# SP's loop written out, two casts moved from VectorE to ScalarE, and one unit's delay in a Mamba block with routed experts

## The chip, the cores and the metric

The kernel runs on one core of a Trainium2 chip. The metric is the device time of one execution in microseconds. Before the change three runs gave 630.09, 630.14 and 632.28, median 630.14.

## The reference

Input x is 8 sequences of 512 tokens of 128 numbers. One layer of two parts, each with a residual and a layer norm:

```
xz = x @ W_in.T                      # 256 inner channels and 256 gate channels
x_conv = silu(depthwise conv of 4 taps over time + b)
dt, B, C = x_conv @ W_xproj.T        # 1, 16 and 16 numbers per token
delta = softplus(dt @ W_dt.T + b_dt)
h[t] = exp(delta*A) * h[t-1] + delta*B*x_conv      # 16 states per channel
y = sum over states of C*h, + D*x_conv, times silu(z)
x = layernorm(x + y @ W_out.T)
e = the best of 8 experts by x @ Wr; w = softmax over the best two, its first
x = layernorm(x + w * (gelu(x @ W1[e]) @ W2[e]))
```

## The kernel before, in words

The eight sequences are eight batches, numbered 0 to 7. A batch is cut into 16 units (NU): unit i takes one half of the 256 channels (i % 2) and a pair of the 16 states. The tiles are 128 channels by 512 steps of time, twice for the pair. For each unit:

- TensorE makes the input of the recurrence in `UB` from the turned u (`uT`) and diagonals of B (`make_ub`, L588), two PSUM banks of it in turn;
- ScalarE makes the decay `da` = exp(delta*A) (`decay`, L904, two halves, four buffers);
- VectorE runs the recurrence as two scans into `hs` (`scan`, L1122);
- GpSimd multiplies by C, `hc` = `hs` * `csb` (`times_c`, L1407);
- TensorE turns `hc` and sums it over the states in `Y` (`y_sum`, L603), four units behind (YLAG).

TensorE's program is written in slots. Slot i sums the y of unit i-4, makes UB of unit i+1, and then does what else stands at i. Beside the units run the stages of the next batch (projections, convolution, softplus, `u` = delta * x_conv and its turn by `turn_u`, L560) and of the batch before (turn and gate of y, output projection `out_proj` L568 into `CB`, residual `add_residual` L1135, statistics L1142 to L1149, the root on GpSimd in `norm` L1422 to L1428, `normalize` on ScalarE L916). The numbers at the head of the file say at which unit each stands on its engine: PE_UT1 the turn of the second half of u, DVE_RES the residual, DVE_STAT the statistics, POOL_NORM the root. Each engine works strictly in the order of its own program, and semaphores tie the engines together. A turn into `CB` waits until the residual has read `CB`.

Batches 0, 1, 6 and 7 are written out in every engine's program; 2 to 5 are two rounds of a loop over pairs, in `sequences` (L366). Batch 7 has a body of its own, `last_body`: it routes the tokens of the first six batches meanwhile (`turn_tokens` L743, `logits` L750, `choose`). At its unit 1 VectorE writes the tokens' numbers into the rows of `x1` (`token_numbers`, L1189) and the tile numbers as floats into `tno` (`tile_shares`, L1194), and fills `share` (L1195, L1197); the integer tile numbers come from an iota on GpSimd (L1442) at the start of batch 7.

SP issues all transfers of this part. `spread_c` (L448) loads the C rows of a pair of units into `csb`, of which there are two; `load_tokens` (L415) loads the tokens of the next batch, and waits for the residual of the batch before the running one. After the batches the tokens are sorted by expert in DRAM and go through the experts in 39 tiles of 128 tokens.

Of the kernel before, what the change touches and what calls it, by code (L numbers as in the profile page):

```python
# [11 lines left out]
B, L, DM = 8, 512, 128  # L12
# [28 lines left out]
PE_CONV1 = 9  # L41
PE_OUT = 11
PE_UT0 = 12
PE_UT1 = 13
ACT_UT = 0
ACT_SKIP = 2
ACT_DT = 4
# [11 lines left out]
GATE_AT = 8  # L59
DVE_LOG = 4  # L60
DVE_DELTA = 8
DVE_RES = 12
DVE_STAT = 13
POOL_U = 8
POOL_NORM = 14
SP_B_OUT = 4
SP_DIAG0 = 5
SP_DIAG1 = 1
# [7 lines left out]
LAST_STAT = 13  # L76
LAST_NORM = 14
LAST_NORM_IN = 4
STAGE = 4
XW = DM + 2  # L80
NTOK = NT * P
# [37 lines left out]
class Tile:  # L119

    def __init__(self, ring, base):
        self.n = RING * ring + base
        self.const = isinstance(self.n, int)
        self.k, self.turn = base % RING, ring + base // RING
        self.s = base % STAGE
        self.sturn = RING // STAGE * ring + base // STAGE

# [8 lines left out]
def build(nc, x, xT, winN, winzT, conv_w, conv_b, wxT, w_dt, b_dt, a_log, d_skip, woutT, wr, w1, w2, out):  # L137
    ctx = ExitStack()
    with ctx:
        def sb(name, shape, dt=F32):  # L140
            return ctx.enter_context(nc.sbuf_tensor(name, shape, dt))
# [4 lines left out]
        def sem(name):  # L146
            return ctx.enter_context(nc.semaphore(name))
# [47 lines left out]
        x1 = sb("x1", [P, NT, XW])  # L195
# [9 lines left out]
        room = hs[:, :, :, :].rearrange("p a h t -> p (a h t)")  # L205
        rows_at, turned_at, res_at = 0, RING * XW, RING * XW + STAGE * P
        xs_sb = room[:, rows_at:turned_at].rearrange("p (i c) -> p i c", c=XW)
# [37 lines left out]
        past, tno, share = per_tile_row(u), per_tile_row(ex), per_tile_row(sq[:, 0, :, :])  # L245
        tnoi = per_tile_row(relu).bitcast(mybir.dt.int32)
        expf = sb("expf", [1, NSL])
        exps = sb("exps", [1, NSL], mybir.dt.int32)
        wtop = sb("wtop", [P, NT])
        st2 = sb("st2", [P, STAGE, 6])  # L250
        mv2 = sb("mv2", [P, STAGE, 2])
        ve2 = sb("ve2", [P, STAGE])
        rs2 = sb("rs2", [P, STAGE])
        num = sb("num", [P, RING], mybir.dt.uint32)
        toki = sb("toki", [P, NT], mybir.dt.int32)
# [49 lines left out]
        s_z = sem("z_ready")  # L305
# [27 lines left out]
        s_tok = sem("numbers_in_rows")  # L333
        s_iot = sem("index_patterns")
        s_tri = sem("route_constants")
        s_tn = sem("tile_numbers")
        s_sh = sem("tile_shares")
# [28 lines left out]
        def sequences(eng, body, last):  # L366

            body(Batch(0, 0))
            body(Batch(0, 1))
            with eng.Fori(1, B // 2 - 1) as pair:  # L370
                body(Batch(pair, 0))
                body(Batch(pair, 1))
            body(Batch(0, B - 2))
            last(Batch(0, B - 1))
# [13 lines left out]
        def _(sp):  # L388
# [93 lines left out]
                    if p == SP_DIAG1:  # L482
                        diag_in(b, 1)

            sequences(sp, body, last_body)
            sp.wait_ge(s_ub, B * NU)
            sp.dma_start(w1_sb.rearrange("p (e h) -> p e h", e=NE), w1).then_inc(s_we, 16)
            sp.wait_ge(s_hc, B * NU)
# [21 lines left out]
        def _(pe):  # L510
# [45 lines left out]
            def turn_u(b, h, bank):  # L556

                pe.wait_ge(s_u, NH * b.n + h + 1)
                for j in range(TT):
                    last = nc.tensor.transpose(bank[:, j * P:(j + 1) * P], u[:, h, j * P:(j + 1) * P], ident[:, :])  # L560
                last.then_inc(s_ut, 1)
# [108 lines left out]
            def body(b):  # L670
                nb, n2 = b.step(1), b.step(2)
                for i in range(NU):
# [30 lines left out]
                    if i == PE_UT0:  # L703
# [4 lines left out]
                        turn_u(nb, 0, PJ)  # L708
                    if i == PE_UT1:
                        if b.first:  # L710
# [109 lines left out]
        def _(act):  # L820
# [76 lines left out]
            def decay(b, i):  # L897
                p, h = divmod(i, 2)
                n = b.unit(i)
                if i == 0:  # L900
                    act.wait_ge(s_dl, b.n + 1)
                for a in range(2):
                    wait(act, s_h, 2 * (n - NB4) + a + 1)
                    nc.scalar.activation(da[:, i % NB4, a, :], delta[:, b.par, h, :], ACT.Exp,  # L904
                                         scale=A[:, h, 2 * p + a:2 * p + a + 1]).then_inc(s_a, 1)
# [36 lines left out]
            def u_in(b, h):  # L942
                copy_u(b, h, (PJ, CB)[h][:, :])
# [60 lines left out]
            def exp_difference(part):  # L1004
                a, e = PARTS[part]
                act.wait_ge(s_dd, part + 1)
                nc.scalar.activation(wtop[:, a:e], m2[:, a:e], ACT.Exp).then_inc(s_ed, 1)

            def last_body(b):
                for s in range(NS):  # L1010
                    decay(b, s)
                    if s in (ACT_UT, ACT_UT + 1):
                        u_in(b, s - ACT_UT)
                    if s == ACT_SKIP:
                        skip(b)
                    if s == LAST_NORM_IN:
                        normalize(b.step(-2))
                    if s in (ACT_Y, ACT_Y + 1):
                        copy_y(b.step(-1), s - ACT_Y)
                    early_copies(NS + s)  # L1020
                    if s == NS - 1:
                        exp_difference(0)
                normalize(b.step(-1))
                for h in range(NH):
                    copy_y(b, h)
# [45 lines left out]
        def _(dve):  # L1071
# [88 lines left out]
            def body(b):  # L1160
                nb = b.step(1)
                post = not b.first
                for i in range(NU):
                    scan(b, i)
                    if i == GATE_AT and post:
                        gate(b.step(-1), 1 - b.buffer(GATE_AT))
                    if DVE_LOG <= i < DVE_LOG + 4:
                        log_step(nb, i - DVE_LOG)
                    if i == DVE_DELTA:
                        make_delta(nb)  # L1170
                    if i == DVE_RES and post:
                        add_residual(b.step(-1))
                    if i == DVE_STAT and post:
                        stats(b.step(-1))
                        mean_var(b.step(-1))
# [8 lines left out]

            AX = mybir.AxisListType.X

            def token_numbers():
                dve.wait_ge(s_z, 2 * B)
                nc.vector.tensor_copy(x1[:, :, DM + 1:DM + 2], toki[:, :].unsqueeze(2)).then_inc(s_tok, 1)  # L1189

            def tile_shares():

                dve.wait_ge(s_tn, 1)
                nc.vector.tensor_copy(tno, tnoi).then_inc(s_sh, 1)  # L1194
                nc.vector.memset(share, 1.0).then_inc(s_sh, 1)  # L1195
                dve.wait_ge(s_sh, 2)
                nc.vector.memset(share[:, :, NE - 1:NE], float(1 - NE)).then_inc(s_sh, 1)  # L1197
# [111 lines left out]
            def last_body(b):  # L1309
                for i in range(NU):  # L1310
                    scan(b, i)
                    if i == 1:
                        token_numbers()
                        tile_shares()
                    if i == GATE_AT:
                        gate(b.step(-1), 1 - b.buffer(GATE_AT))
                    if i == LAST_CHOOSE:
                        choose(0)
                    if i == NU - 1:
                        weigh(0)  # L1320
                    if i == LAST_RES:
                        add_residual(b.step(-1))
                    if i == LAST_STAT:
                        stats(b.step(-1))
                        mean_var(b.step(-1))
                place_early()
                gate(b, 1)
                add_residual(b, PJ)
                stats(b)
                mean_var(b)  # L1330
# [47 lines left out]
        def _(pool):  # L1378
# [51 lines left out]
            def body(b):  # L1430
                post = not b.first
                for i in range(NU):
                    times_c(b, i)
                    if i == POOL_U:
                        make_u(b.step(1))
                    if i == POOL_NORM and post:
                        norm(b.step(-1))
# [90 lines left out]
```

## Time and profile before

| | |
|---|---|
| profiled execution | 630.68 us |
| its span | 629.0 us |
| mean granted TensorE clock | 0.92 |
| TensorE busy | 528.3 us (84%) |
| VectorE busy | 449.4 us (71%) |
| ScalarE busy | 393.8 us (63%) |
| GpSimd busy | 453.0 us (72%) |

One execution is profiled. The span reaches from the first to the last instruction; the execution's own time is 1.7 us longer. Batches 2 to 7 lie between about 151 and 485 us, the sorting of tokens between 485 and 535, the experts from 535 to the end. In the rows, PE is TensorE, PEld its weight loads, DVE VectorE, ACT ScalarE and POOL GpSimd. "SPq" is an issue of the SP queue. A number in brackets at a row's end is the idle time of its engine just before, and what ended it.

### The profile page before, as it was taken

To read this page: it belongs to the slowest core of one execution; us is meant where nothing else is said; L and a number is where in the kernel's file an instruction comes from. 1 tells how busy PE (TensorE), PEld (TensorE's weight loads), DVE (VectorE), ACT (ScalarE), POOL (GpSimd) and SP (SyncE) were. 2 spreads that over 40 slices of the span, in tenths; PEclk is the share of its full clock that TensorE was granted. 3 is DMA by queue.
4 is the path that set the end of the run, shared out by engine and by line. 5 is a ranking of instruction groups with operands and counts; after the bars stand their busy time and mean duration, and the time that the engine had idled before them with its cause. 6 is when DMAs were issued, how large, how long until landed. Compare 5 with 4: busy or idle time off the path is not lost.

```text
span 629.0 us, 13118 instructions
## 1 busy us (share of the span) xinstructions
PE 528.3 (84%) x4523; PEld 423.0 (67%) x4524; DVE 449.4 (71%) x709; ACT 393.8 (63%) x625; POOL 453.0 (72%) x299
## 2 busy tenths in 40 slices
PE   7787998899999999599999999796977620899990
PEld 4346686677778768477867777685966510899990
DVE  2357885988998896579889898998589350266662
ACT  2879598468858967385897688564431011677750
POOL 1037883998987988578798879986557677188884
PEclk9998999999999999699999999997979555799996
DMA  7281488344333442413242424424114111222210
GB/s 224 93 339 65 140 193 197 103 148 134 142 132 90 169 138 86 137 68 139 84 168 77 157 91 150 153 90 159 43 68 168 34 47 56 48 72 70 68 46 6
DMA packets 38343, 72.12 MB, mean 115 GB/s; under 512 B 13438, under 2 KB 24066, under 8 KB 35984
## 3 DMA queue, kind: packets, MB, share of 16 engines
q1 hardware_dynamic: 36016, 67.13, 33.3%
q0 software_dynamic: 2272, 4.24, 2.1%
q8 instruction: 37, 0.61, 0.4%
q14 instruction: 18, 0.15, 0.1%
HBM read 61.84 MB, written 9.97 MB: 114 GB/s over the span
## 4 chain that ended last, share of the span: by engine, by line
PE 43%; POOL 15%; issue 14%; DVE 11%; ACT 10%; DMA 5%; SPq 1%; POOLq 0%; DVEq 0%; ACTq 0%
PE UB L588 13%; PE Y L603 10%; DVE hs L1122 6%; POOL out_dram L1479 6%; PE PJ L523 5%; DMA csb<-C_rows 4%; POOL hc L1407 4%; ACT da L904 3%; POOL sorted_tokens L1468 3%; PE CB L523 3%; PE CB L568 3%; ACT sq L871 2%; DVE sq L1105 1%; PE Y L598 1%; PE UB L786 1%
## 5 line engine op out<-in xcount | busy, mean ns | idle before, releaser
L1407 POOL TENSOR_TENSOR hc<-hs,csb 128x1024 f32<-128x1024 f32 x128 | 325.9, 2560 | 122.3 <-DMA csb<-C_rows 48.3
L1122 DVE TENSOR_TENSOR_SCAN hs<-da,UB 128x512 f32<-128x512 f32 x256 | 293.3, 1201 | 61.2 <-PE UB L588 57.1
L904 ACT ACTIVATE da<-delta,A 128x512 f32<-128x512 f32 x256 | 173.2, 717 | 59.3 <-DVE hs L1122 58.0
L588 PE MATMUL UB<-diagb,uT 64*128 64x128 f32 x2048 | 155.4, 291 | 15.6 <-DVE hs L1122 15.2
L588 PEld LDWEIGHTS UB<-diagb,uT 64*128 64x128 f32 x2048 | 129.9, 189 | 39.4 <-DVE hs L1122 20.9
L603 PE MATMUL Y<-ident,hc 128*128 128x128 f32 x1024 | 137.8, 279 | 12.4 <-POOL hc L1407 12.4
L603 PEld LDWEIGHTS Y<-ident,hc 128*128 128x128 f32 x1024 | 118.2, 144 | 38.0 <-issue 20.2
L1479 POOL DMA_INDIRECT out_dram<-hs,num x39 | 40.3, 1033 | 10.9 <-issue 8.7
L1344 DVE SCALAR_TENSOR_TENSOR hs<-Y,hs 128x128 f32<-128x128 f32 x39 | 13.7, 351 | 47.7 <-PE Y L795 39.3
L871 ACT ACTIVATE sq<-ex,logp 128x1024 f32<-128x1024 f32 x32 | 36.6, 1148 | 15.4 <-DVE sq L1105 15.1
L786 PE MATMUL UB<-hs,da 128*128 128x128 f32 x312 | 43.3, 284 | 0.0
L795 PE MATMUL Y<-w_sb,da 128*128 x312 | 40.9, 275 | 0.0
L1468 POOL DMA_INDIRECT sorted_tokens<-x,slot x32 | 31.2, 974 | 13.2 <-issue 12.9
L786 PEld LDWEIGHTS UB<-hs,da 128*128 128x128 f32 x312 | 40.0, 201 | 0.0
L795 PEld LDWEIGHTS Y<-w_sb,da 128*128 128x128 f32 x312 | 37.8, 192 | 0.0
L523 PE MATMUL PJ<-x,wconv 128*128 128x512 f32 (+1 forms) x64 | 33.7, 657 | 2.7 <-ACT zraw L939 2.7
L1048 ACT ACTIVATE da<-UB 128x512 f32<-128x512 f32 x39 | 23.3, 597 | 16.4 <-PE UB L786 16.4
L1488 POOL TENSOR_TENSOR rs<-ve,half_neg 128x1 f32<-128x1 f32 x39 | 22.5, 577 | 14.2 <-DVE ve L1357 13.0
L1038 ACT COPY da<-diagb 128x512 f32 x39 | 24.2, 619 | 11.9 <-DVE exps L1306 8.1
L1105 DVE SCALAR_TENSOR_TENSOR sq<-sq 128x1024 f32<-128x1024 f32 x24 | 28.9, 1202 | 0.5 <-ACT sq L871 0.3
L916 ACT ACTIVATE x<-rs,shifts,rstd 128x128 f32 (+1 forms) x32 | 13.1, 482 | 25.2 <-POOL shifts L1428 25.2
L774 PE MATMUL CB<-ident,hs 128*128 128x128 f32 x20 | 5.8, 289 | 26.0 <-DMA hs<-sorted_tokens 26.0
(183 smaller groups left out, 594.3 us busy)
## 6 DMA issues: line engine op xcount, KB each, us to landing
csb<-C_rows SPq DMA_DIRECT2D x64, 512.0 KB, 3.7
diagb<-B_diagonals SPq DMA_DIRECT2D x16, 1024.0 KB, 6.5
sorted_tokens<-zero SPq DMA_DIRECT2D x1, 2600.0 KB, 19.8
hs<-sorted_tokens SPq DMA_DIRECT2D x40, 65.0 KB, 1.8
B_diagonals<-sz SPq DMA_DIRECT2D x2, 1024.0 KB, 6.4
xtok<-in_x SPq DMA_DIRECT2D x8, 256.0 KB, 3.1
w_sb<-in_w SPq DMA_DIRECT2D x1, 2048.0 KB, 14.3
diagb<-in_w SPq DMA_DIRECT2D x1, 2048.0 KB, 7.6
```

The lines of the kernel that those rows point to most:

```text
L523: last = nc.tensor.matmul(bank, wconv[:, h, k, :], xflat[:, bass.ds(b.n * XS + k, L)], start=(k == 0), stop=(k == KC - 1))
L588: last = nc.tensor.matmul(token_rows(b.buffer(i), r, j), uT[rows, b.par, j, h, :], diagb[rows, g, j, :, at:at + 2], start=True, stop=True)
L603: last = nc.tensor.matmul(Y[:, h, j * P:(j + 1) * P], hc[:, i % NB4, a, j * P:(j + 1) * P], ident[:, :], is_transpose=True, start=False, s ...
L786: last = nc.tensor.matmul(hidden(j)[:, c * P:(c + 1) * P], w1_tile[:, j.s, c * P:(c + 1) * P], xsT[:, j.s, :], start=True, stop=True)
L795: last = nc.tensor.matmul(Y[:, j.k % 2, 0:DM], hidT[:, j.s, c * P:(c + 1) * P], w2_sb[:, c * DM:][:, bass.ds(e, DM)], start=(c == 0), stop ...
L871: nc.scalar.activation(sq[:, i % NSQ, :, :], ex[:, :, :], ACT.Square, bias=logp[:, i:i + 1]).then_inc(s_sq, 1)
L904: nc.scalar.activation(da[:, i % NB4, a, :], delta[:, b.par, h, :], ACT.Exp, scale=A[:, h, 2 * p + a:2 * p + a + 1]).then_inc(s_a, 1)
L1105: nc.vector.scalar_tensor_tensor(sq[:, i % NSQ, :, :], sq[:, i % NSQ, :, :], LOG_PQ[i][1], before, ALU.add, ALU.mult).then_inc(s_lg, 1)
L1122: nc.vector.tensor_tensor_scan(hs[:, i % NB4, a, :], da[:, i % NB4, a, :], UB[b.buffer(i)][:, :, :, a].rearrange("p j t -> p (j t)"), 0.0, ...
L1407: nc.gpsimd.tensor_tensor(hc[:, i % NB4, :, :], hs[:, i % NB4, :, :], csb[:, p % NCB, :, :], ALU.mult).then_inc(s_hc, 1)
L1468: nc.gpsimd.indirect_dma_start(xs_d, bass.IndirectOffsetOnAxis(ap=slot[:, t:t + 1], axis=0), x1[:, t, :], None).then_inc(s_sc, 16)
L1479: nc.gpsimd.indirect_dma_start(out, bass.IndirectOffsetOnAxis(ap=num[:, n % RING:n % RING + 1], axis=0), res[:, n % RING, :], None, bounds ...
```

## The change

Three things:

1. SP's program for the batches is a plain sequence of eight bodies and no longer uses `sequences`. The other engines keep their loop.
2. The two conversions of integer numbers to floats (`x1[..., DM+1]` and `tno`) stand in ScalarE's program behind the decay of unit 3 of batch 7, and no longer in VectorE's at unit 1. The semaphores stay the same, so VectorE's second fill of `share` now waits for ScalarE.
3. In batches 1 to 6 the residual stands behind the scan of unit 13 on VectorE (it was 12), the statistics behind 14 (13), the root behind the product of unit 15 on GpSimd (14), and in batches 0 to 6 the turn of u's second half in slot 14 of TensorE (13). In batch 7 these places stay.

```diff
-PE_UT1 = 13
+PE_UT1 = 14
...
-DVE_RES = 12
-DVE_STAT = 13
+DVE_RES = 13
+DVE_STAT = 14
...
-POOL_NORM = 14
+POOL_NORM = 15
...
+ACT_NUMBERS = 3
...
-            sequences(sp, body, last_body)
+            for n in range(B - 1):
+                body(Batch(0, n))
+            last_body(Batch(0, B - 1))
...
+            def token_numbers():
+                act.wait_ge(s_z, 2 * B)
+                nc.scalar.copy(x1[:, :, DM + 1:DM + 2].rearrange("p t c -> p (t c)"), toki[:, :]).then_inc(s_tok, 1)
+
+            def tile_numbers():
+                act.wait_ge(s_tn, 1)
+                nc.scalar.copy(tno, tnoi).then_inc(s_sh, 1)
+
             def last_body(b):
                 for s in range(NS):
                     decay(b, s)
+                    if s == ACT_NUMBERS:
+                        token_numbers()
+                        tile_numbers()
...
-            def token_numbers():
-                dve.wait_ge(s_z, 2 * B)
-                nc.vector.tensor_copy(x1[:, :, DM + 1:DM + 2], toki[:, :].unsqueeze(2)).then_inc(s_tok, 1)
-
             def tile_shares():
 
-                dve.wait_ge(s_tn, 1)
-                nc.vector.tensor_copy(tno, tnoi).then_inc(s_sh, 1)
                 nc.vector.memset(share, 1.0).then_inc(s_sh, 1)
                 dve.wait_ge(s_sh, 2)
                 nc.vector.memset(share[:, :, NE - 1:NE], float(1 - NE)).then_inc(s_sh, 1)
...
                     if i == 1:
-                        token_numbers()
                         tile_shares()
```

TensorE at the end of batch 1 (the lines are the same at the end of each batch), from the second half of the output projection on. Before:

```order
L568 MATMUL CB<-wout,yg 128x128 x4
L560 MATMUL PJ<-ident,u 128x128 x4
L603 MATMUL Y<-ident,hc 128x128 x8
L588 MATMUL UB<-diagb,uT 128x128 x8
L560 MATMUL CB<-ident,u 128x128 x4
L603 MATMUL Y<-ident,hc 128x128 x8
L588 MATMUL UB<-diagb,uT 128x128 x8
L603 MATMUL Y<-ident,hc 128x128 x8
L588 MATMUL UB<-diagb,uT 128x128 x8
```

and now (every line number of TensorE is three higher):

```order
L571 MATMUL CB<-wout,yg 128x128 x4
L563 MATMUL PJ<-ident,u 128x128 x4
L606 MATMUL Y<-ident,hc 128x128 x8
L591 MATMUL UB<-diagb,uT 128x128 x8
L606 MATMUL Y<-ident,hc 128x128 x8
L591 MATMUL UB<-diagb,uT 128x128 x8
L563 MATMUL CB<-ident,u 128x128 x4
L606 MATMUL Y<-ident,hc 128x128 x8
L591 MATMUL UB<-diagb,uT 128x128 x8
```

The turn of u's second half (CB<-ident,u) has moved from in front of the UB of unit 15 to behind it.

VectorE at the end of batch 6 and in the first units of batch 7: residual (rs), statistics (st, mv), the scans (hs), the casts and the fills of `share` (sq). Before:

```order
L1122 SCALAR_TENSOR_TENSOR hs<-da,UB 128x512 x8
L1135 TENSOR_TENSOR rs<-CB,xtok 128x512
L1122 SCALAR_TENSOR_TENSOR hs<-da,UB 128x512 x2
L1142 BN_STATS st<-rs 128x6 x4
L1147 MEMSET vare 128x4
L1149 BN_AGGR mv<-st 128x2 x4
L1122 SCALAR_TENSOR_TENSOR hs<-da,UB 128x512 x8
L1189 CAST x<-toki 128x32
L1194 CAST ex<-relu 1x624
L1195 MEMSET sq 1x624
L1197 MEMSET sq 1x39
L1122 SCALAR_TENSOR_TENSOR hs<-da,UB 128x512 x14
```

and now:

```order
L1136 SCALAR_TENSOR_TENSOR hs<-da,UB 128x512 x10
L1149 TENSOR_TENSOR rs<-CB,xtok 128x512
L1136 SCALAR_TENSOR_TENSOR hs<-da,UB 128x512 x2
L1156 BN_STATS st<-rs 128x6 x4
L1161 MEMSET vare 128x4
L1163 BN_AGGR mv<-st 128x2 x4
L1136 SCALAR_TENSOR_TENSOR hs<-da,UB 128x512 x6
L1203 MEMSET sq 1x624
L1205 MEMSET sq 1x39
L1136 SCALAR_TENSOR_TENSOR hs<-da,UB 128x512 x14
```

Residual and statistics stand two scan instructions later, that is one unit, so six instead of eight scans follow the statistics ahead of the numbers; the two casts are gone.

ScalarE in batch 7 from the skip term of unit 2 on (`cx` are copies of turned tokens, `x` the normalizing of batch 5, `yg` the copies of batch 6's y). Before:

```order
L838 ACTIVATE sq<-xc,dsk 128x512 x2
L1002 COPY cx<-PJ 128x512
L904 ACTIVATE da<-delta,A 128x512 x4
L916 ACTIVATE x<-rs,shifts,rstd 128x128 x4
L1002 COPY cx<-PJ 128x512
L904 ACTIVATE da<-delta,A 128x512 x2
L1002 COPY cx<-PJ 128x512
L904 ACTIVATE da<-delta,A 128x512 x2
L889 COPY yg<-Y 128x512
L904 ACTIVATE da<-delta,A 128x512 x2
L889 COPY yg<-Y 128x512
```

and now:

```order
L841 ACTIVATE sq<-xc,dsk 128x512 x2
L1005 COPY cx<-PJ 128x512
L907 ACTIVATE da<-delta,A 128x512 x2
L1014 CAST x<-toki 128x32
L1018 CAST ex<-relu 1x624
L907 ACTIVATE da<-delta,A 128x512 x2
L919 ACTIVATE x<-rs,shifts,rstd 128x128 x4
L1005 COPY cx<-PJ 128x512
L907 ACTIVATE da<-delta,A 128x512 x2
L1005 COPY cx<-PJ 128x512
L907 ACTIVATE da<-delta,A 128x512 x2
L892 COPY yg<-Y 128x512
```

The casts stand between the decays of units 3 and 4.

## Rows read from the trace of the kernel before

**Rows 1.** The page, part 4: the chain that ended last, by engine.

```profile
PE 43%; POOL 15%; issue 14%; DVE 11%; ACT 10%; DMA 5%; SPq 1%; POOLq 0%; DVEq 0%; ACTq 0%
```

**Rows 2.** Windows, batches 3 and 7: length, PE, PEld, DVE, ACT, POOL busy, clock.

```profile
204.00:257.00 53.00, 49.03 (x443) 37.40 (x441) 44.92 (x49) 40.98 (x61) 45.70 (x22) 0.99 0.37 127
425.00:485.00 60.00, 48.68 (x438) 43.15 (x436) 46.91 (x60) 20.46 (x37) 36.94 (x21) 0.86 0.31 110
```

**Rows 3.** Waits: engine line <- releaser, us in total, times, longest.

```profile
POOL hc L1407 <- DMA csb<-C_rows: 48.3, 2, 37.1
...
DVE rs L1135 <- PE CB L568: 10.6, 6, 1.9
```

**Rows 4.** Timeline, end of batch 2: start, us, engine, line, tiles, count, [idle before].

```profile
190.75 1.20 PE L588 MATMUL UB<-diagb,uT 64*128 64x128 f32 x16
...
193.26 0.69 DVE L1135 TENSOR_TENSOR rs<-CB,xtok 128x512 f32<-128x512 f32 x1 [1.94 <-PE CB L568]
...
195.41 0.66 PE L560 MATMUL CB<-ident,u 128*128 128x128 f32 x4
...
196.11 0.85 DVE L1142 BATCH_NORM_STATS2 st<-rs 128x6 f32<-128x128 f32 x4
...
196.85 0.56 ACT L895 COPY uT<-CB 128x512 f32<-128x512 f32 x1
...
197.29 8.97 DVE L1122 TENSOR_TENSOR_SCAN hs<-da,UB 128x512 f32<-128x512 f32 x8
...
199.65 1.19 PE L588 MATMUL UB<-diagb,uT 64*128 64x128 f32 x16 [0.56 <-DVE hs L1122]
...
200.26 1.32 ACT L838 ACTIVATE cx<-xc,dsk 128x512 f32<-128x512 f32 x2
...
201.87 1.19 PE L588 MATMUL UB<-diagb,uT 64*128 64x128 f32 x16
...
202.96 0.72 ACT L904 ACTIVATE da<-delta,A 128x512 f32<-128x512 f32 x1 [0.16 <-DVE hs L1122]
```

**Rows 5.** Timeline, slot 4 of batch 3.

```profile
214.41 0.66 PE L598 MATMUL Y<-ident,cx 128*128 128x128 f32 x4 [0.35 <-ACT yg L889]
```

**Rows 6.** Timeline, SP where its loop turns back.

```profile
247.22 0.34 SPq L415 DMA_DIRECT2D xtok<-in_x  x1
251.73 8.04 SPq L448 DMA_DIRECT2D csb<-C_rows  x2
```

**Rows 7.** Timeline, TensorE just behind its own loop-back.

```profile
260.06 1.97 PE L603 MATMUL Y<-ident,hc 128*128 128x128 f32 x8 [5.96 <-POOL hc L1407]
```

**Rows 8.** Timeline, units 0 to 4 of batch 7.

```profile
424.32 0.76 POOL L1442 IOTA relu<- 1x624 int32 x1
424.41 5.39 DVE L1189 CAST x<-toki 128x32 f32<-128x32 int32 x1
...
425.07 4.67 POOL L1407 TENSOR_TENSOR hc<-hs,csb 128x1024 f32<-128x1024 f32 x2
...
427.06 1.20 PE L588 MATMUL UB<-diagb,uT 64*128 64x128 f32 x16
...
430.18 0.58 DVE L1195 MEMSET sq<- 1x624 f32 x1
...
430.90 6.84 DVE L1122 TENSOR_TENSOR_SCAN hs<-da,UB 128x512 f32<-128x512 f32 x6
...
433.29 2.08 PE L588 MATMUL UB<-diagb,uT 64*128 64x128 f32 x16 [3.56 <-DVE hs L1122]
...
440.49 1.11 PE L598 MATMUL Y<-ident,sq 128*128 128x128 f32 x4 [2.38 <-ACT yg L889]
...
443.24 1.20 PE L588 MATMUL UB<-diagb,uT 64*128 64x128 f32 x16
```

**Rows 9.** Groups by line and form: a ScalarE copy between SBUF tiles.

```profile
L1038 ACT COPY da<-diagb 128x512 f32 x39 | 24.2, 619 | 11.9 <-DVE exps L1306 8.1 <-issue 1.2
```

**Rows 10.** Timeline: TensorE after a wait of 2.10 us.

```profile
106.64 1.09 PE L603 MATMUL Y<-ident,hc 128*128 128x128 f32 x8 [2.10 <-POOL hc L1407]
```

## The prediction

> **What bounds the kernel now.** I read the chain of waits by engine first: TensorE holds 43% of it, no other engine more than 15% [rows 1]. The windows then show two kinds of stretch [rows 2]. In the 53 us of batch 3 TensorE is busy for 49.0, VectorE for 44.9 and GpSimd for 45.7. In batch 7 nobody is full: TensorE is busy for 48.7 of 60 us, and its granted clock falls to 0.86 on average. So a batch in the middle is paced by TensorE, with short pieces where another engine is the late one, and batch 7 has holes. The waits list names one of the short pieces: the residual on VectorE waits for the output projection 6 times, 10.6 us together [rows 3]. The timeline of batch 7 names the hole: two casts on VectorE of 5 us and more [rows 8].
>
> The change touches both. The sum is made against the profiled execution, 630.68 us (span 629.0, with 1.7 around it); the median of the runs is 630.14, half a microsecond lower.
>
> **Part A: residual, statistics, root and turn one unit later, batches 1 to 6.** I redo the end of batch 2 with its own durations [rows 4].
>
> Before: the UB of unit 13 is ready at 190.75 + 1.20 = 191.95, but VectorE stands at the residual for 1.94 us, until 193.26, and its scan of unit 13 starts about 0.6 later, at 193.87. Statistics fill 196.11 to 197.29 (1.18). Four units of scans then take 8.97, so 2.24 each, and unit 15 ends at 197.29 + 4.48 = 201.8. TensorE's UB of the next batch's unit 1 needs that scan and starts at 201.87.
>
> Now: scan 13 from 192.0 to 194.3, the residual (0.6) to 194.9, its projection being long done. Scan 14 needs the UB of unit 14, which ended where the turn starts, at 195.41, and so runs from 195.5 to 197.7. Statistics to 198.9, scan 15 to 201.2. That is 0.6 us earlier. The wait of 1.94 is not saved whole: 0.1 to 0.2 in front of scan 13 and 0.6 in front of scan 14 come in its place, both for TensorE, which paces this piece.
>
> TensorE itself: it does the same work between 195.41 and the next batch's unit 1, only with the turn (0.66) behind UB 15 instead of in front of it. It had idled 0.56 at 199.65 and about 0.1 at 201.87, so it can be 0.65 earlier at most and 0.6 with the scans. The added wait: in slot 14 the turn of u's second half waits for the residual; behind it in TensorE's queue stand the y sum of unit 11 and the next batch's first UB. The residual is done at 194.9, and TensorE gets there at about 197.5, so the wait is hidden by 2.6 us.
>
> ScalarE: the copy of the turned half starts at 196.85 now and not before 198.2 then. Behind it stand two decays, the skip term and two decays: copy start to skip start is about 1.7 us (0.5 for the copy, 1.25 for a pair of decays), and the skip's start to the next free moment is 202.80 - 200.26 = 2.54 (the decay at 202.96 had waited 0.16). So ScalarE is free at 198.2 + 1.7 + 2.54 = 202.5 instead of 202.96 for that decay, 0.45 earlier. That is the smallest of the three, and it counts, because the softplus of the next batch follows and TensorE waits for this ScalarE chain in slot 4, by 0.35 us at 214.41 [rows 5]. I take 0.45 for each batch.
>
> GpSimd's root (1.8 us) now follows the product of unit 15 instead of holding it up; y is summed four units later, so this costs and gains nothing.
>
> Batches 1 to 5: 5 x 0.45 = 2.25 us. Batch 6 goes into part B as 0.5, because batch 7 starts without a softplus. The bounds: 0.65 a batch from TensorE's own idle time; below, -0.5 a batch if ScalarE's chain starts 1 us later than I worked out. Batch 0 has only the turn moved, and what follows is held by a transfer of C rows, on which GpSimd and then TensorE wait (2.10 us of it at 106.64 [rows 10]): nothing.
>
> **Part B: the casts leave VectorE.** The first cast is issued at 424.41, the second runs with it, and the next scan starts at 430.90: 6.5 us. The casts end when GpSimd's two products (425.07, 4.67 us) end, not after the time that their sizes would take [rows 8]. This trace agrees as to the casts, 5.39 us beside GpSimd; no row here shows a long memset beside it.
>
> What comes instead, with everything 0.5 earlier than before: scan of unit 1 ends at about 424.0 (it ended where the cast begins, minus 0.5). The fill of `share`, 0.58 at 430.18, to 424.6. Then VectorE waits for ScalarE: its decay of unit 3 ends at about 424.5, the token numbers take some 0.25, and the tile numbers need the iota (0.76, at 424.32 before, now about 423.7 behind the root) and about 0.71, from the 0.62 us of a copy of 512 numbers [rows 9] and a little for 624. So 425.5. The second fill, 0.1, and scan 2 starts at 425.7 instead of 430.90: 5.2 earlier. As bounds for the pair of casts on ScalarE I take 0.6 us (one copy of 512) and 5.4 (what one took on VectorE); the value is near the lower because the row is of the same engine.
>
> TensorE then: the UB of unit 3 at 427.06 moves to 426.5; with a turn and a y sum behind it the UB of unit 4 is reached at 429.2, and scan 2 is done at 427.9. So the wait of 3.56 is gone, and this UB starts at 429.2 instead of 433.29: 4.1 us. After that wait its 16 matmuls took 2.08 instead of 1.20: the granted clock had dropped to its lower level. At 440.49 it still is low, and at 443.24 high again [rows 8]. From 433.29 to 440.49 were 7.2 us, 2.38 of them waiting; the 4.8 of work go at 1.20/2.08 of the time, 2.8, so 2.0 gained. What is late next is the same ScalarE chain for the y copies, which again leaves TensorE waiting for some 2.4 us until 434.4. From 440.49 to 443.24 are 12 matmuls in 2.75 us; at the high clock 8 take 1.09 [rows 10], so 12 about 1.6: 1.2 gained, if the clock survives the 2.4 us. After 2.10 us it survived [rows 10], after 3.56 it did not; 2.4 is nearer to the first, so I count it.
>
> Part B: 4.1 + 2.0 + 1.2 = 7.3 us. From 443.24 on the order of work is the one of before.
>
> **Part C: SP without a loop.** In the trace SP has issued the tokens' load at 247.22 and its next load at 251.73, when GpSimd frees the buffer [rows 6]; the branch back lies in these 4.5 us and costs nothing. With part A the tokens' load comes about 1 us later and the next one 1.9 earlier, since scan 13 is earlier; the cover shrinks to 1.5, and then a branch might have shown. Without one nothing does. The jump that costs is TensorE's own, 5.96 us idle at 260.06 [rows 7], and it stays. So 0 us; bounds: 0.2 gained, and the loss of the last rival.
>
> Sum: 2.25 + 7.3 + 0 = 9.55; 630.68 - 9.55 = 621.1. The median will lie somewhat lower, as before; I say 621.0.
>
> **The rivals.**
> - *The batches give nothing.* ScalarE's chain starts late (its slack is only 0.45) or TensorE's pace swallows the 0.6 us. For it: TensorE's busy share in batch 3. Against it: its two idle pieces. Only part B is left, with the 0.5: 630.7 - 7.3 = 623.4.
> - *VectorE is still blocked at the fills.* If the fill of 624 numbers, or ScalarE's casts, must wait for GpSimd's products, scan 2 starts near 430.4 as before. For it: the casts. Against it: ScalarE's copies beside GpSimd elsewhere show no such stretch. Left are part A and the 0.5: 630.7 - 2.75 = 627.9.
> - *The clock drops at the 2.4 us wait.* Minus 1.2: 622.3. This lies within the forecast's own range.
> - *Slower: SP's longer program has to be fetched.* A straight program of eight bodies might stall where the loop's did not, at the price of the one fetch stall seen, 5.96 us [rows 7], in the loads of C rows that GpSimd needs. At one stall 627; from two on the change is no gain (633.0); in each of the four batches that were a loop, 645. Against it: batches 0, 1, 6 and 7 were straight on SP already and GpSimd waits for C rows only twice in the whole trace [rows 3], at the start and in batch 1.
>
> **Numbers.** Forecast (with the clock rival) 0.68; batches nothing 0.12; fills blocked 0.10; slower 0.05; more gained than worked out, as when the 2.4 us wait shrinks too (below 618), 0.05. The forecast's own range is 619 to 623.5. The range for 8 in 10 takes in both weaker gains: 618 to 628. About 0.5%, 3.2 us, is what a measurement can tell from no change. Faster by more than that (below 627.0): 0.68 + 0.12 + 0.05 and a little of the blocked case, 0.86. Within: 0.09. Slower: 0.05.
>
> **What would show it.** In the new trace: the residual without an idle time ahead of it and scan 13 right after its UB; batches 2 to 6 each beginning some 0.45 us nearer to the one before; the second fill of `share` about 1.1 us after the first and scan 2 behind it; no wait over 3 us on TensorE in units 2 to 4 of batch 7; its y sum of unit 0 about 6 us earlier and at the high clock. A fill of several us, a turn on which ScalarE's chain hangs by more than 1 us, or a GpSimd product waiting for C rows in batches 2 to 6 would show the sum wrong.

## The result, and the profile after

The changed kernel took 622.05 us (median of 4 runs, 619.67 to 623.92) against 630.43 beside it: a ratio of 0.986, 95% interval 0.982 to 0.990. Forecast were 621.0, between 618 and 628. The profiled execution took 623.92, the longest of the four, 6.8 us less than the profiled one of before, where the sum forecast 9.55.

The page of the changed kernel: span, busy time by engine, and the chain that ended last.

```profile
span 622.2 us, 13063 instructions
...
PE 528.3 (85%) x4523; PEld 423.6 (68%) x4524; DVE 444.4 (71%) x707; ACT 393.6 (63%) x627; POOL 453.6 (73%) x299
...
PE 47%; ACT 14%; POOL 12%; issue 12%; DVE 10%; DMA 4%; POOLq 0%; ACTq 0%; DVEq 0%; SPq 0%
```

Beside [rows 1], TensorE's share of the chain has risen from 43 to 47%. VectorE has lost 5 us of work (449.4 to 444.4), the two casts; ScalarE's busy time is the same within 0.2 us.

The timeline at the end of batch 2 of the changed kernel, in the columns of [rows 4]:

```profile
190.68 1.20 PE L591 MATMUL UB<-diagb,uT 64*128 64x128 f32 x16
...
192.03 2.33 DVE L1136 TENSOR_TENSOR_SCAN hs<-da,UB 128x512 f32<-128x512 f32 x2 [0.77 <-PE UB L591]
...
194.28 0.67 DVE L1149 TENSOR_TENSOR rs<-CB,xtok 128x512 f32<-128x512 f32 x1
...
195.55 2.33 DVE L1136 TENSOR_TENSOR_SCAN hs<-da,UB 128x512 f32<-128x512 f32 x2 [0.61 <-PE UB L591]
...
197.49 0.66 PE L563 MATMUL CB<-ident,u 128*128 128x128 f32 x4
...
198.18 0.59 ACT L898 COPY uT<-CB 128x512 f32<-128x512 f32 x1 [1.68 <-PE CB L563]
...
198.98 6.75 DVE L1136 TENSOR_TENSOR_SCAN hs<-da,UB 128x512 f32<-128x512 f32 x6
...
201.34 1.19 PE L591 MATMUL UB<-diagb,uT 64*128 64x128 f32 x16 [0.18 <-DVE hs L1136]
...
204.49 0.78 ACT L861 ACTIVATE ex<-PJ,bdt,wdt 128x512 f32<-128x512 f32 x1 [0.22 <-PE PJ L534]
```

The residual has no idle time in front of it; scan 13 starts at 192.03 instead of 193.87, and the UB of the next batch's unit 1 at 201.34 instead of 201.87. The waits of 0.77 and 0.61 in front of scans 13 and 14 are the ones that took the place of the 1.94. The copy of the turned half now waits (1.68 us), and nothing waits for it. The waits list of the changed kernel no longer has the residual behind `CB` that [rows 3] shows 6 times.

SP's queue at the same place: the tokens' load, and 1.9 us later the next load of C rows. It is 1.9 us at the end of batch 3 too, where [rows 6] had 4.5.

```profile
194.97 0.34 SPq L416 DMA_DIRECT2D xtok<-in_x  x1
...
196.85 7.22 SPq L449 DMA_DIRECT2D csb<-C_rows  x2
```

TensorE behind its own jump back, to be read beside [rows 7]:

```profile
258.16 1.97 PE L606 MATMUL Y<-ident,hc 128*128 128x128 f32 x8 [5.36 <-issue]
```

And batch 7, beside [rows 8]:

```profile
420.35 0.76 POOL L1449 IOTA relu<- 1x624 int32 x1
420.66 0.58 DVE L1203 MEMSET sq<- 1x624 f32 x1
420.83 0.24 ACT L1014 CAST x<-toki 128x32 f32<-128x32 int32 x1
...
421.09 9.31 POOL L1414 TENSOR_TENSOR hc<-hs,csb 128x1024 f32<-128x1024 f32 x4
421.14 0.71 ACT L1018 CAST ex<-relu 1x624 f32<-1x624 int32 x1
...
421.94 0.09 DVE L1205 MEMSET sq<- 1x39 f32 x1 [0.70 <-ACT ex L1018]
421.99 4.55 DVE L1136 TENSOR_TENSOR_SCAN hs<-da,UB 128x512 f32<-128x512 f32 x4
...
425.50 1.20 PE L591 MATMUL UB<-diagb,uT 64*128 64x128 f32 x16
...
430.56 1.11 PE L601 MATMUL Y<-ident,sq 128*128 128x128 f32 x4 [2.38 <-ACT yg L892]
...
433.31 2.08 PE L591 MATMUL UB<-diagb,uT 64*128 64x128 f32 x16
...
439.77 1.26 PE L591 MATMUL UB<-diagb,uT 64*128 64x128 f32 x16
```

The casts take 0.24 and 0.71 us on ScalarE beside GpSimd's products. VectorE fills `share` in 0.58 us beside the iota and waits 0.70 for ScalarE; its scan of unit 2 starts 1.33 us behind the start of the first fill. The UB of unit 4 (425.50) waits for nothing. Then comes the wait of 2.38 us for the y copies, as before, and behind it half speed: 16 matmuls in 2.08 us at 433.31, and the next UB only 6.46 us later. The windows of the changed kernel give the granted clock (the number behind POOL's) as 0.50, the lower level, for eight microseconds with TensorE nearly always busy; finer windows have it low from about 429.7, so within the wait, to 439.8:

```profile
430.50:434.50 4.00, 3.94 (x22) 3.61 (x24) 0.00 (x0) 1.71 (x4) 0.95 (x1) 0.50 0.34 131
434.50:438.50 4.00, 4.00 (x25) 3.78 (x22) 2.33 (x2) 0.00 (x0) 1.40 (x1) 0.50 0.00 0
```

To see where the time came from I took one instruction that every batch has, the first matmul of the skip term in slot 4, and the first of the output projection of batch 7, from both timelines. Gain is before minus after, and its growth belongs to the piece between two marks:

| mark | before | after | gain | piece | its share |
|---|---|---|---|---|---|
| batch 1, output projection | 135.77 | 136.10 | -0.33 | start to batch 1 | -0.33 |
| batch 2, slot 4 | 161.30 | 161.24 | 0.06 | end of batch 1 | 0.39 |
| batch 3, slot 4 | 214.41 | 213.89 | 0.52 | end of batch 2 | 0.46 |
| batch 4, slot 4 | 276.36 | 273.74 | 2.62 | end of batch 3, with the jump | 2.10 |
| batch 5, slot 4 | 329.46 | 326.38 | 3.08 | end of batch 4 | 0.46 |
| batch 6, slot 4 | 382.82 | 379.29 | 3.53 | end of batch 5 | 0.45 |
| batch 7, slot 4 | 440.49 | 430.56 | 9.93 | end of 6, units 0 to 3 of 7 | 6.40 |
| batch 7, output projection | 466.43 | 459.54 | 6.89 | units 4 to 11 of 7 | -3.04 |

The end of batch 3 divides by the timelines. The first UB of batch 4 no longer waits for VectorE; it stands 1.30 us earlier, 0.78 more than slot 4 of batch 3 did. The stall at the jump is 5.36 instead of 5.96, another 0.60. Behind it the clock was back at its upper level at 262.3, 4.1 us after the stall, where before it took until 265.8, 5.7 us after it; the 0.72 that is left fits this. The first UB of batch 4, before and now:

```profile
252.91 1.19 PE L588 MATMUL UB<-diagb,uT 64*128 64x128 f32 x16 [0.72 <-DVE hs L1122]
...
251.61 1.19 PE L591 MATMUL UB<-diagb,uT 64*128 64x128 f32 x16
```

Behind batch 7's output projection nothing changes: the last output projection stands at 6.91, and the span is 6.8 shorter.

### The profile page after: what moved, and what is told of

Its sections match the earlier page's. It is cut to its first block, busy times and chain, and to the rows that moved or that the text cites. A ratio compares the mean times of both kernels' runs of the same rounds, so it can differ in the third digit from the quotient of the medians.

```text
span 622.2 us, 13063 instructions
## 1 busy us (share of the span) xinstructions
PE 528.3 (85%) x4523; PEld 423.6 (68%) x4524; DVE 444.4 (71%) x707; ACT 393.6 (63%) x627; POOL 453.6 (73%) x299
## 4 chain that ended last, share of the span: by engine, by line
PE 47%; ACT 14%; POOL 12%; issue 12%; DVE 10%; DMA 4%; POOLq 0%; ACTq 0%; DVEq 0%; SPq 0%
PE UB L591 14%; PE Y L606 11%; POOL out_dram L1486 6%; DVE hs L1136 5%; PE PJ L526 5%; ACT da L907 5%; POOL sorted_tokens L1475 3%; PE CB L526 3%; DMA csb<-C_rows 3%; PE CB L571 3%; POOL hc L1414 2%; ACT sq L874 2%; PE PJ L534 2%; ACT relu L863 1%; DVE sq L1119 1%
```

## The experiments

The kernel before was run beside each set on the same chip; its medians there were 632.5, 634.9 and 631.1, so only the ratios compare between sets. A ratio of 0.001 is 0.63 us. Expectations written in microseconds are to be read against the kernel before of the same set.

| kernel | median us | ratio to before | interval |
|---|---|---|---|
| SP's program alone | 632.1 | 1.000 | 0.997 to 1.003 |
| the delay alone | 626.9 | 0.991 | 0.988 to 0.995 |
| the casts alone | 623.9 | 0.987 | 0.984 to 0.991 |
| changed, SP in its loop | 622.5 | 0.985 | 0.981 to 0.988 |
| changed, once more | 620.6 | 0.984 | 0.981 to 0.988 |
| changed, turn back in slot 13 | 621.4 | 0.985 | 0.982 to 0.988 |
| changed, token cast on VectorE | 624.8 | 0.989 | 0.986 to 0.993 |
| changed, 18 matmuls in the wait | 625.2 | 0.984 | 0.980 to 0.987 |
| changed, y copies sooner in batch 7 | 621.2 | 0.977 | 0.974 to 0.981 |
| changed, TensorE straight | 615.6 | 0.970 | 0.967 to 0.974 |
| both of these | 611.3 | 0.963 | 0.960 to 0.966 |
| and y copies sooner everywhere | 604.9 | 0.960 | 0.957 to 0.964 |

### One part at a time

SP's program written out, in the kernel before:

```diff
-            sequences(sp, body, last_body)
+            for n in range(B - 1):
+                body(Batch(0, n))
+            last_body(Batch(0, B - 1))
```

> The kernel before with SP's program alone written out. Theory (residual's order and casts make the whole gain, SP's loop hid in its waits): no change, 630 +- 1 us, TensorE's wait at its own loop-back still 5.4 to 6.0 us. Rival (SP's branch disturbed the others; without it TensorE's stall at batch 4 is shorter): 628 to 629 us, the wait 5.4 us or less.

Ratio 1.000, so SP's loop alone costs nothing that shows, with an interval of some 2 us on each side. TensorE's stall at its own jump was 6.47 us in this trace, longer than both sides had written down; the rival's shorter stall did not come.

The four numbers alone:

```diff
-PE_UT1 = 13
+PE_UT1 = 14
-DVE_RES = 12
-DVE_STAT = 13
+DVE_RES = 13
+DVE_STAT = 14
-POOL_NORM = 14
+POOL_NORM = 15
```

> The kernel before with the four places moved by one unit, SP in its loop, casts on VectorE. Theory: 0.44 us in each of the batch ends of 1, 2, 4, 5, and about 2.1 at the end of batch 3, where TensorE reaches its loop-back 0.8 us earlier and pays less for it: 3.9 us in all, 626.5. Rival A (the 2.1 at batch 3 is SP's missing branch): 2.7 us, 627.7. Rival B (with the shorter cover SP's own branch now shows): 628 or more, and a late load of C rows at the start of batch 4.

Ratio 0.991, between 3 and 8 us. The marks of its trace against those of before give 0.38 for the end of batch 1, 0.46 for 2, 0.75 for 3, 0.45 for 4 and 0.44 for 5. So the four plain batch ends repeat the changed kernel's numbers within 0.02, and the 2.10 at batch 3 does not repeat: the theory had that wrong. A late load of C rows (rival B) did not come. Rival A, that the rest of the 2.10 hangs on SP's missing branch, is not ruled out. With the residual later and SP in its loop, the end of batch 3 gave 0.75 here and 0.83 in the trace of the changed kernel with SP in its loop; in the six traces with SP straight it gave 1.07 to 2.10. That is one microsecond, which the times can't resolve.

The casts alone on ScalarE, places and SP as before:

> The kernel before with the two casts alone on ScalarE. Theory (the gain of the 6.5 us hole is partly given back because the wait of 2.4 us for the y copies drops TensorE's clock): batch 7 gains 3 to 3.5 us, 627 us, and in the trace the UB behind that wait takes 2.1 us for 16 matmuls. Rival (the clock falls there by chance or only with the earlier batches' timing): the full 7 us, 623.

Ratio 0.987, 623.9 us: about 8 us, the number of the rival. But the trace shows neither theory whole. Its gain in batch 7 is 5.7 us. The clock does fall behind the wait of 2.38 us, only later and for a shorter time: the 4 matmuls behind the wait run at the high clock, the next 8 and the UB's 16 do not, and the following UB is again at the high one. The timeline of TensorE in this kernel:

```profile
435.32 0.66 PE L599 MATMUL Y<-ident,sq 128*128 128x128 f32 x4 [2.38 <-ACT yg L890]
...
435.81 1.81 PE L604 MATMUL Y<-ident,hc 128*128 128x128 f32 x8
...
437.56 1.99 PE L589 MATMUL UB<-diagb,uT 64*128 64x128 f32 x16
...
441.83 1.20 PE L589 MATMUL UB<-diagb,uT 64*128 64x128 f32 x16
```

The two parts gave 0.009 and 0.013 and together 0.014 to 0.016, with intervals of 0.0035 on each side: their sum of 0.022 is more than was measured together. By the traces they add: between the output projections of batches 1 and 7 the delay alone gained 3.2 us and the casts alone 6.3, and the two traces of the changed kernel 7.2 and 9.7, the first of them with the long stretch of half speed.

The changed kernel with SP in its loop again (`sequences(sp, body, last_body)` for the three lines above):

> The changed kernel with SP back in its loop. Theory (SP costs nothing either way): the same as the changed kernel, 622 +- 1. Rival (the branch shows once the residual is later, since SP has only 1.9 us between the tokens' load and the next load of C rows): 1 to 6 us slower, with GpSimd waiting for C rows at the start of batch 2 or 4.

The same time as the changed kernel within the intervals, 0.985. SP has 1.7 us between the tokens' load and the next load there, against 1.9 without the loop, and no late C rows show, so the branch is hidden in it.

### The clock behind the wait

The changed kernel once more, for its own scatter:

> The changed kernel itself once more, as the neighbour of the other three on one chip. Both theories: ratio 0.985 +- 0.003 to the kernel before. Theory (after one and the same wait of 2.38 us in unit 4 of batch 7 TensorE's half speed lasts now about 3, now about 9 us, by chance): its profile may show either, and the runs scatter by some 3 us. Rival (the changed kernel always pays the 9 us there): its profile again shows 16 matmuls in 2.08 us at the UB of unit 5 and 6.4 us to the next UB.

Ratio 0.984, six runs from 618.5 to 624.3. Its trace has the same wait of 2.38 us at the same place, and half speed behind it for a shorter time. The windows of this second trace:

```profile
430.00:434.00 4.00, 4.00 (x29) 3.54 (x29) 0.00 (x0) 1.59 (x3) 1.07 (x1) 0.62 0.34 131
434.00:438.00 4.00, 4.00 (x43) 3.70 (x42) 2.78 (x3) 0.00 (x0) 2.74 (x2) 1.00 0.00 0
```

The granted clock is 0.62 on average in the first 4 us and full in the next 4, where the first trace had eight at 0.50. Batch 7 gains 6.3 us here instead of 3.4. The theory holds: what differs is how long the half speed lasts, not whether it comes. Ten traces have this wait. In six of them the granted clock was at its upper level ahead of it (both of the changed kernel, the casts alone, SP in its loop, the turn in slot 13, TensorE straight), and in all six it fell, for 3 to 4 us in five and for about 9 in the profiled run of the changed kernel. In the other four (before, SP alone, the delay alone, the token cast on VectorE), which still have a longer wait for scan 2 in batch 7, it was at the lower level already. Why one trace of six stays low so much longer is open.

The length of the wait is not all that decides. Earlier in the same traces, in batch 1, TensorE waits for a product of GpSimd (the place of [rows 10]). In the trace of the changed kernel that wait was 2.32 us, and the clock stayed at its upper level; with the turn in slot 13 it was 1.70 us, and the clock fell for 3.4 us:

```profile
106.95 1.09 PE L606 MATMUL Y<-ident,hc 128*128 128x128 f32 x8 [2.32 <-POOL hc L1414]
...
106.59 1.89 PE L606 MATMUL Y<-ident,hc 128*128 128x128 f32 x8 [1.70 <-POOL hc L1414]
```

So these runs give no length of wait below which the clock is safe.

Eighteen matmuls without use in slot 3 of batch 7, just ahead of the wait:

```diff
+                    if i == 3:
+                        for j in range(18):
+                            nc.tensor.matmul(CB[:, 3 * P:4 * P], ident[:, :], ident[:, :], start=True, stop=True)
```

> The changed kernel with 18 matmuls without use (ident by ident into a free quarter of a PSUM bank) in slot 3 of batch 7, in the 2.4 us in which TensorE waits for the y copies. Theory (the clock falls because TensorE idles there; no work waits for anything else): high clock behind the wait, units 4 to 6 about 3 us faster: 618 to 619. Rival (the clock's fall has another cause than this wait): the 18 matmuls change nothing or add up to 0.5 us, 622.

```profile
433.07 4.18 PE L732 MATMUL CB<-ident 128*128 128x128 f32 x36
...
437.09 0.60 PE L601 MATMUL Y<-ident,sq 128*128 128x128 f32 x4
...
438.49 1.20 PE L591 MATMUL UB<-diagb,uT 64*128 64x128 f32 x16
```

The wait is filled, and everything behind it runs at the high clock: 0.60 for the 4 matmuls and 1.20 for the UB, with the UB only 1.4 us behind them instead of 2.75. So the idle time is what drops the clock there. The 18 matmuls (36 records: the trace has two for each such statement, as it has 16 for the 8 statements of a UB) took 4.0 us, not 2.4, and the skip term starts 1.5 us later than it would; batch 7 gains 6.3 us, no more than in the second trace of the changed kernel. The whole time is the same, 0.984, against an expected 618 to 619. The theory of the clock stands; that a filler pays was wrong.

The y copies of batch 6 one unit sooner on ScalarE, in batch 7 only:

```diff
-                    if s in (ACT_Y, ACT_Y + 1):
-                        copy_y(b.step(-1), s - ACT_Y)
+                    if s in (LAST_Y, LAST_Y + 1):          # LAST_Y = 5
+                        copy_y(b.step(-1), s - LAST_Y)
                     early_copies(NS + s)
```

> The changed kernel, with ScalarE's copies of batch 6's y in batch 7 one unit sooner (behind the decays of units 5 and 6), so ahead of the copy of turned tokens that waits for TensorE. Theory (the 2.38 us wait of TensorE for these copies costs itself and the clock behind it, some 3 us of half speed): the wait is gone, the clock stays high through units 4 to 6, and batch 7 is 4 to 6 us shorter: 616 to 618. Rival (the wait only moves to the copy of turned tokens or to VectorE, and the clock falls anyway): 620 to 622.

```profile
432.09 0.57 ACT L893 COPY yg<-Y 128x512 f32<-128x512 f32 x1
...
433.65 0.60 PE L602 MATMUL Y<-ident,sq 128*128 128x128 f32 x4
...
435.05 1.19 PE L592 MATMUL UB<-diagb,uT 64*128 64x128 f32 x16
...
438.53 1.20 PE L592 MATMUL UB<-diagb,uT 64*128 64x128 f32 x16
```

The copy is done at 432.7, before TensorE asks for it; there is no wait and no fall of the clock, and the UBs of units 5 and 6 come at 435.05 and 438.53. Batch 7 gains 10.6 us against before, 4.3 more than the second trace of the changed kernel. The ratio is 0.977, 0.007 better than the changed kernel's 0.984 in another set, which is 4.4 us and within the expected 4 to 6. The 621.2 itself looks like the rival's number only because the kernel before took 634.9 in this set; the rival's signs, a wait that moves and a clock that falls anyway, are not in the trace.

### What holds the casts, and where the turn may stand

The smaller cast back on VectorE, in front of the first fill, the tile numbers staying on ScalarE:

```diff
+                dve.wait_ge(s_z, 2 * B)
+                nc.vector.tensor_copy(x1[:, :, DM + 1:DM + 2], toki[:, :].unsqueeze(2)).then_inc(s_tok, 1)
                 nc.vector.memset(share, 1.0).then_inc(s_sh, 1)
```

> The changed kernel with the smaller cast, the token numbers (32 for each of 128 partitions), back on VectorE ahead of the first fill, the tile numbers on ScalarE. Theory (a VectorE cast beside GpSimd's products is held until they end, whatever its size): the cast lasts 3 to 5.5 us and the hole is back, 626 to 628. Rival (the 5.4 us were the conversion of the tile numbers, 624 in one partition, or a slow conversion as such): the cast lasts under 0.5 us and the time is that of the changed kernel.

```profile
422.11 5.29 DVE L1203 CAST x<-toki 128x32 f32<-128x32 int32 x1
...
422.68 4.66 POOL L1415 TENSOR_TENSOR hc<-hs,csb 128x1024 f32<-128x1024 f32 x2
422.73 0.71 ACT L1018 CAST ex<-relu 1x624 f32<-1x624 int32 x1 [0.20 <-POOL relu L1450]
...
427.45 0.58 DVE L1204 MEMSET sq<- 1x624 f32 x1
```

One cast of 32 numbers a partition lasts 5.29 us on VectorE, until 427.40; GpSimd's two products end at 427.34. On ScalarE the cast of 624 numbers beside the same products takes 0.71. Nor is the conversion slow as such. The same trace has one on VectorE of eight times the numbers, at the program's start, where GpSimd has nothing to do:

```profile
8.80 0.28 DVE L1104 CAST key<-hc 128x256 f32<-128x256 int32 x1
```

Neither the size nor the conversion is what it costs, then, but the products beside it. In this trace the gain in batch 7 is gone, with the clock at the lower level from 432.0 to 449.1. It is the trace of the longest of the five runs, 629.9; the median of 624.8 (0.989) is 3 to 4 us above the changed kernel in the same set, and 1.2 below the 626 to 628 that were expected. The intervals of the two ratios just overlap.

The turn back in slot 13 (`PE_UT1 = 13`), the rest as changed:

> The changed kernel with the turn of u's second half back in slot 13, residual and statistics staying one unit later. In the changed trace the residual ended at 194.95 and TensorE would reach the turn at 195.34. Theory (the residual's delay alone makes the 0.44 us a batch; the turn's place is free): within 0.5 us of the changed kernel. Rival (TensorE blocks on the residual there, as the turn's move suggests): 0.5 us or more lost in each of seven batches, 3 to 5 us slower than the changed kernel.

```profile
193.90 0.67 DVE L1149 TENSOR_TENSOR rs<-CB,xtok 128x512 f32<-128x512 f32 x1
...
194.96 0.66 PE L563 MATMUL CB<-ident,u 128*128 128x128 f32 x4
...
200.96 1.19 PE L591 MATMUL UB<-diagb,uT 64*128 64x128 f32 x16 [0.18 <-DVE hs L1136]
```

The residual ends at 194.57, TensorE comes to the turn at 194.96 and waits for nothing. The time is that of the changed kernel, 0.985, and the four plain batch ends gain 0.39 to 0.46, as there. So it is the place of the residual and its statistics that counts, and not the turn's.

### TensorE's own jump, and a faster version

TensorE's program written out like SP's:

> The changed kernel with TensorE's program for the batches written out too. Theory (the stall of 5.4 us at the start of batch 4 is the jump back in TensorE's own program, and half speed follows from it): no wait over 1 us there, 6 to 8 us gained: 614 to 616. Rival (a longer program is fetched more often, or the stall is a wait for another engine): the stall stays or comes at other places, 620 to 626.

```profile
252.83 1.19 PE L591 MATMUL UB<-diagb,uT 64*128 64x128 f32 x16
...
253.96 1.09 PE L606 MATMUL Y<-ident,hc 128*128 128x128 f32 x8
...
255.50 1.19 PE L591 MATMUL UB<-diagb,uT 64*128 64x128 f32 x16 [0.45 <-DVE hs L1138]
```

This is the start of batch 4. The y sum at 253.96 follows the UB without a wait, where [rows 7] had 5.96 us and half speed behind it. The clock stays at its upper level there. The end of batch 3 gains 9.0 us instead of 2.1 or 1.7, and the ratio is 0.970.

> Both edits on the changed kernel: TensorE written out, and the y copies of batch 6 one unit sooner in batch 7. Theory (two separate places, so their gains add): 609 to 612. Rival (one of them takes the other's gain through the clock): no better than the better of the two alone.

0.963, and 611.3 us: with 0.984, 0.977 and 0.970 the gains over the changed kernel are 0.007, 0.014 and together 0.021. They add.

At last ScalarE's y copies one unit sooner in all batches (`ACT_Y = 5`), which takes the 0.35 us of [rows 5] away:

> The kernel with TensorE written out and the y copies sooner in batch 7, and now also one unit sooner in batches 1 to 6 (behind the decays of units 5 and 6). Theory (TensorE waits 0.35 to 0.43 us for this copy in slot 4 of each batch, and is the pace of the batch): 0.4 us less in each of six batches, ratio lower by 0.004, 609. Rival (the wait moves to the C rows' copy or the squares behind it on ScalarE): no change, or up to 1 us slower.

```profile
209.80 0.58 ACT L895 COPY yg<-Y 128x512 f32<-128x512 f32 x1
...
212.18 0.60 PE L602 MATMUL Y<-ident,cx 128*128 128x128 f32 x4
```

The copy ends at 210.4, 1.8 us before the skip term that needs it. The marks of the batches are 0.93 us nearer to each other than before the change, where the changed kernel had 0.45. The median is 604.9, the ratio 0.960; its interval overlaps that of the version without this edit, but by the trace it is 0.48 us a batch, 2.4 us in five batches. This is the fastest kernel of the case.

## Why the prediction was right, and where it was not

- **The end of a batch** was forecast at 0.45 us, worked out from three chains. Measured: 0.39, 0.46, 0.46, 0.45 in the trace of the changed kernel, and 0.38 to 0.46 in that of the delay alone. Scan 13, residual, scans 14 and 15 came within 0.1 us of the times written down. ScalarE, which I took as the tightest chain, was not: it waits for TensorE at the softplus (0.22 us idle in front of 204.49 in the timeline of the end of batch 2 above), and the 0.45 is what TensorE and the scans give. The trace of before had the same wait, in the row below, and the forecast did not use it. By the chain that does set the pace I had worked out 0.6, so the 0.45 came out right by way of a chain that didn't hold anything up; that is luck.

```profile
205.02 0.78 ACT L858 ACTIVATE ex<-PJ,bdt,wdt 128x512 f32<-128x512 f32 x1 [0.22 <-PE PJ L531]
```

- **The turn's place** needed no such care. The forecast spoke of a wait hidden by 2.6 us; the experiment shows that the old slot would have done.
- **The casts**: forecast that scan 2 starts 5.2 us sooner, and the skip term of batch 7 6.1 us sooner with the 0.5 of batch 6. Measured 6.4, and scan 2 came 5.4 us sooner on the same count. The rule of the Trainium skill that was used, "SBUF — State Buffer", section "Who interferes with whom", agrees with the trace in both halves: the cast on VectorE is held for 5.29 us until GpSimd ends, the fill of 624 numbers is not (0.58), nor is ScalarE (0.71). In one point the trace goes further: the Trainium skill has the one wait for a whole instruction of the other, and here the cast stood through two products of GpSimd that ran one behind the other (4.66 us).
- **The clock at the 2.4 us wait: this step failed.** "After 2.10 us it survived, after 3.56 it did not; 2.4 is nearer to the first, so I count it" gave +1.2 us. Measured was a loss: 3.0 us in the profiled run, about 0.1 in the second trace, and 0.05 to 0.3 in the other four in which the clock fell at this wait. The wait's length of 2.38 was right, and so was the size of what the high clock is worth (with the wait filled the next UB came 1.4 instead of 2.75 us behind the skip term). The choice of the nearer row was not a measurement. The kernel before had a row for the question itself, the same wait at 440.49, but there the clock was already low, and I read nothing from it. Nor does the choice hold by length, as the waits of 2.32 and 1.70 us above show.
- **Batch 7 as a whole** was forecast at 7.3 and gave 3.4 in the profiled trace and 6.3 in the second. With SP in its loop, the turn in slot 13 or TensorE straight, which leave batch 7 alone, it gave 6.1 to 6.3; so the profiled trace is the odd one, and the usual error of this part is 1.0 to 1.2.
- **The end of batch 3** gave 2.1 us instead of 0.45. It was forecast like the others, but there the limit is the first UB and not the second (the wait of 0.72 us in front of it goes), and TensorE's stall at its jump, and the half speed behind it, differ from trace to trace. This covered part of what the clock took, so the forecast of 621.0 is nearer to 622.05 than its terms deserve.
- **SP** at nothing: right within some 2 us, by two experiments. Whether its branch has a part in the end of batch 3, by up to a microsecond, stays open.
- Of the rivals, the drop of the clock at the wait came about, and was dearer in the profiled run than the 1.2 us it was given; the other three did not: the batches gave their 0.45, the fills were not blocked, and SP's longer program cost nothing.

## What to carry to other kernels

A long VectorE cast or copy in a row beside GpSimd's work is a wait and not a cost of its size: move it to ScalarE, or to a place where GpSimd is quiet. When a hole in TensorE's work is closed, look for the next one behind it, since a wait of 2 to 3 us can cost more in half speed afterwards than in itself; the cheapest cure was to reorder the engine that it waits for, one unit sooner, and not to fill the hole. And where TensorE stands at a loop's start for several microseconds in front of an instruction whose inputs are long there, write its program out before anything else: here it took the ratio from 0.984 to 0.970.

## What the runs showed of the hardware

- TensorE's jump back in its loop left it idle for 5.1 to 6.5 us in eleven traces, and none of it was left in the three kernels whose TensorE program was written out. SP, VectorE, ScalarE and GpSimd jump too, and no such stall shows on them. The six traces with SP straight and the residual later have 5.1 to 5.7 us, the other five (before among them) 6.0 to 6.5. Whether SP's jump at the same time lengthens TensorE's is not settled; SP straight alone had 6.47, and the times show no difference.
- Ahead of the idle time of 2.38 us the clock was at its upper level in six traces, and it fell to 1.2 GHz each time, for 3 to 9 us behind the wait. In batch 1 it did not fall after 2.10 us ([rows 10]) or 2.32 (the changed kernel), and did after 1.70 (the turn in slot 13) and 1.98 (SP in its loop).
- A VectorE cast of 32 numbers a partition lasted 5.29 us beside two products of GpSimd, and one of 256 numbers 0.28 us with GpSimd idle.
- The start of batch 2 lay up to 1.1 us earlier and 4.5 later in the traces than in that of before, with no edit to batch 0 or 1 that would explain it; GpSimd's wait for C rows behind the large clearing store stands there, 10.6 us in the earliest trace without further edits, 11.2 before and 13.4 in a late one. In ten of the fourteen traces the clock also fell behind it, for about 3.5 to about 10 us; before, in the two traces of the changed kernel and in the fastest kernel it did not. That is the largest scatter that was seen, and its cause was left unexplored.
